# Edge-count products ahead of the weight transposes in a graph-attention kernel

### Which function is being tuned?

```python
h_src = nfeats[src]; h_dst = nfeats[dst]
e = h_src @ attn_w[0, :64] + h_dst @ attn_w[0, 64:] + attn_b[0]
e = jnp.where(e >= 0, e, 0.2 * e)
m = h_src @ proj_w[:, :64].T + efeats @ proj_w[:, 64:].T
e_max = segment_max(e, dst)
e_exp = jnp.exp(e - e_max[dst])
alpha = e_exp / segment_sum(e_exp, dst)[dst]
z = segment_sum(alpha[:, None] * m, dst)
out = relu(concatenate([nfeats, z], axis=1) @ apply_w.T + apply_b)
result = layernorm(nfeats + out)
```

### What does the change do?

PE's products with `above_last` and `holds` move ahead of the weight transposes, and the product for the first-edge row moves ahead of the projection product. `above_last` is stored as bf16, with a bf16 column of ones, and has a semaphore of its own. DVE's copies of the transposed weights come behind the search, and its copy of `edge_w` behind the copy of the first-edge row.

```diff
--- before.py
+++ after.py
@@ -165,7 +165,8 @@
         dst_rows = sb_early("dst_rows", [RQ, RE])
         prev_i = sb_early("prev_i", [RQ, 1], I32)
         prev_f = sb_early("prev_f", [RQ, 1])
-        above_last = sb_early("above_last", [RQ, NWP])
+        above_last = sb_early("above_last", [RQ, NWP], BF16)
+        ones_col16 = sb_early("ones_col16", [RQ, 1], BF16)
         holds = sb_early("holds", [RQ, NWP])
         below = sb_early("below", [WC, RE])
         count_in_row = sb_early("count_in_row", [WC, 5])
@@ -299,6 +300,7 @@
         s_a2t = sem("s_a2t")
         s_ew = sem("s_ew")
         s_holds = sem("s_holds")
+        s_above = sem("s_above")
         s_rows = sem("s_rows")
         s_local = sem("s_local")
         s_local16 = sem("s_local16")
@@ -728,24 +730,25 @@
 
         @block.tensor
         def _(pe):
+            pe.wait_ge(s_above, 1)
+            for c in range(5):
+                nc.tensor.matmul(bank[2][0:WC, c:c + 1], above_last[:, c * WC:(c + 1) * WC], ones_col16[:],
+                                 start=True, stop=True)
+            pe.wait_ge(s_holds, 1)
+            for c in range(5):
+                nc.tensor.matmul(bank[3 + c][0:WC, 0:RE], holds[:, c * WC:(c + 1) * WC], dst_rows[:],
+                                 start=True, stop=True).then_inc(s_rows, 1)
             pe.wait_ge(s_ident, 2)
             pe.wait_ge(s_weights[4], 16)
             nc.tensor.transpose(bank[0][0:F, 0:F], a2_sb[:], ident[0:F, 0:F])
             pe.wait_ge(s_weights[5], 16)
             pe.wait_ge(s_weights[6], 16)
             nc.tensor.transpose(bank[0][:, 64:128], a1_twice[:], ident[0:F, 0:F]).then_inc(s_wt, 1)
+            pe.wait_ge(s_first_diag, 1)
+            nc.tensor.matmul(across_ps, across_ones, first_diag, start=True, stop=True).then_inc(s_first_row, 1)
             pe.wait_ge(s_a2t, 1)
             pe.wait_ge(s_weights[3], 16)
             nc.tensor.matmul(bank[1][0:FV, 0:F], proj_sb[:], a2_t[:], start=True, stop=True).then_inc(s_ew, 1)
-            pe.wait_ge(s_holds, 1)
-            for c in range(5):
-                nc.tensor.matmul(bank[2][0:WC, c:c + 1], above_last[:, c * WC:(c + 1) * WC], ones_col[0:RQ, :],
-                                 start=True, stop=True)
-            for c in range(5):
-                nc.tensor.matmul(bank[3 + c][0:WC, 0:RE], holds[:, c * WC:(c + 1) * WC], dst_rows[:],
-                                 start=True, stop=True).then_inc(s_rows, 1)
-            pe.wait_ge(s_first_diag, 1)
-            nc.tensor.matmul(across_ps, across_ones, first_diag, start=True, stop=True).then_inc(s_first_row, 1)
             pe.wait_ge(s_srcf, 1)
             for c in range(4):
                 nc.tensor.transpose(bank[1][:, c * WC:(c + 1) * WC], win_src[:, c, :], ident[0:WC, 0:WC])
@@ -919,6 +922,7 @@
             nc.vector.memset(edge_w[:], 0.0)
             nc.vector.memset(attn_dst[:], 0.0).then_inc(s_pad, 1)
             nc.vector.memset(ones_col[:], 1.0)
+            nc.vector.memset(ones_col16[:], 1.0)
             dve.wait_ge(s_iota, 1)
             nc.vector.tensor_copy(ident[:], iota_i[:, 0:P]).then_inc(s_ident, 1)
             dve.wait_ge(s_ident, 1)
@@ -935,7 +939,8 @@
             nc.vector.tensor_copy(dst_rows[:], dst_rows_i[:])
             done(nc.vector.tensor_copy(prev_f[:], prev_i[:]))
 
-            nc.vector.tensor_scalar(above_last[:], starts[0:RQ, :], dst_rows[:, RE - 1:RE], None, ALU.is_gt)
+            nc.vector.tensor_scalar(above_last[:], starts[0:RQ, :], dst_rows[:, RE - 1:RE], None, ALU.is_gt
+                                    ).then_inc(s_above, 1)
             done(nc.vector.tensor_scalar(holds[:], starts[0:RQ, :], prev_f[:], None, ALU.is_gt))
             nc.vector.tensor_tensor(holds[:], holds[:], above_last[:], ALU.subtract).then_inc(s_holds, 1)
             nc.vector.memset(ones3[:], 1.0)
@@ -943,11 +948,6 @@
             nc.vector.memset(same[:, :, 0:1], 0.0)
             nc.vector.memset(same[:, :, P:P + 1], 0.0)
             done(nc.vector.memset(node_w[:], 0.0))
-            dve.wait_ge(s_wt, 1)
-            nc.vector.tensor_copy(a2_t[:], bank[0][0:F, 0:F]).then_inc(s_a2t, 1)
-            nc.vector.tensor_copy(node_w[0:F, 0:F], bank[0][0:F, 64:128])
-            nc.vector.tensor_copy(node_w[F:P, F:2 * F], bank[0][F:P, 64:128])
-
             for c in range(5):
                 dve.wait_ge(s_rows, c + 1)
                 done(nc.vector.tensor_scalar(below[:], bank[3 + c][0:WC, 0:RE], base[0:WC, c:c + 1], None, ALU.is_lt,
@@ -963,15 +963,19 @@
                 last = nc.vector.tensor_scalar(first_diag[:, c * WC:(c + 1) * WC], ident[0:WC, 0:WC],
                                                first_edge[:, c:c + 1], None, ALU.mult)
             last.then_inc(s_first_diag, 1)
-
-            dve.wait_ge(s_ew, 1)
-            dve.wait_ge(s_weights[7], 16)
-            nc.vector.tensor_copy(edge_w[:, 0:F], bank[1][0:FV, 0:F])
-
+            dve.wait_ge(s_wt, 1)
+            nc.vector.tensor_copy(a2_t[:], bank[0][0:F, 0:F]).then_inc(s_a2t, 1)
+            nc.vector.tensor_copy(node_w[0:F, 0:F], bank[0][0:F, 64:128])
+            nc.vector.tensor_copy(node_w[F:P, F:2 * F], bank[0][F:P, 64:128])
             dve.wait_ge(s_first_row, 1)
             nc.vector.tensor_scalar(start_row[:], across_ps[0:1, :], float(N_EDGES - P), None, ALU.min
                                     ).then_inc(s_start_row, 1)
             nc.vector.tensor_copy(first_row[:], across_ps)
+
+            dve.wait_ge(s_ew, 1)
+            dve.wait_ge(s_weights[7], 16)
+            nc.vector.tensor_copy(edge_w[:, 0:F], bank[1][0:FV, 0:F])
+
             dve.wait_ge(s_weights[10], 16)
             done(nc.vector.tensor_copy(bias_hi[:], bias_f[:]))
             done(nc.vector.tensor_tensor(bias_rest[:], bias_f[:], bias_hi[:], ALU.subtract))
```

### Where does the old version spend its time?

The page is one execution under the profiler, slowest core; times in us unless marked ns, Lnnn a source line. Parts: engine busy times, 40 slices in busy tenths (PEclk is TensorE's granted clock), DMA queues, the critical chain, the costliest instruction groups (busy, mean ns, idle before and its releaser), DMA issues.

```text
span 682.1 us, 18375 instructions
## 1 busy us (share of the span) xinstructions
PE 601.6 (88%) x5196; PEld 542.4 (80%) x5196; DVE 600.5 (88%) x3045; ACT 440.0 (65%) x1267; POOL 469.7 (69%) x481
## 2 busy tenths in 40 slices
PE   5167699999999999999999999999999999998850
PEld 2056688898888899899988898988999899997640
DVE  4456488999999999999999999999999999999982
ACT  0012115787777777777777777777778778777671
POOL 0677777777777777777777777777777777776001
PEclk9559899999999999999999999999999999998885
DMA  3264334666666666666666666665666666663121
GB/s 97 48 147 80 75 75 95 151 158 142 157 137 159 143 148 163 143 147 161 147 143 155 147 145 151 158 150 138 149 162 151 142 155 158 145 151 77 40 56 51
DMA packets 200062, 88.66 MB, mean 130 GB/s; under 512 B 79843, under 2 KB 192567, under 8 KB 199960
## 3 DMA queue, kind: packets, MB, share of 16 engines
q1 hardware_dynamic: 184920, 72.07, 42.5%
q0 software_dynamic: 15040, 15.40, 12.1%
HBM read 61.51 MB, written 25.91 MB: 128 GB/s over the span
## 4 chain that ended last, share of the span: by engine, by line
POOL 47%; DVE 19%; issue 17%; PE 9%; ACT 3%; DMA 2%; POOLq 1%; SPq 0%; DVEq 0%
POOL v_sb L586 46%; DVE hot L1227 4%; DVE stats L1260 4%; DVE r_sb L1243 2%; ACT out_sb L686 2%; DVE y L1270 2%; PE bank L825 2%; PE bank L771 2%; PE bank L829 1%; PE bank L776 1%; PE bank L810 1%; DMA v_sb<-in_x,src_now 1%; PE bank L745 1%; PE bank L814 1%; POOL win_src_i L569 1%
## 5 line engine op out<-in xcount | busy, mean ns | idle before, releaser
L586 POOL DMA_INDIRECT v_sb<-in_x,src_now x448 | 447.2, 998 | 136.7 <-issue 136.3
L686 ACT ACTIVATE out_sb<-r_sb,shift,rstd 112x64 f32<-112x64 f32 x880 | 302.4, 429 | 1.8 <-DVE shift L1219 1.8
L663 ACT COPY vt_sb<-bank 96x512 f32<-96x512 f32 x112 | 65.2, 582 | 209.7 <-PE bank L814 206.7
L825 PE MATMUL bank<-node_w,xt_sb 128*112 128x128 f32 x896 | 183.3, 287 | 0.0
L829 PE MATMUL bank<-y,hot 128*112 128x128 f32 x896 | 173.9, 276 | 7.1 <-DVE hot L1227 6.9
L825 PEld LDWEIGHTS bank<-node_w,xt_sb 128*112 128x112 f32 x896 | 128.2, 179 | 25.7 <-issue 25.7
L1260 DVE BATCH_NORM_STATS2 stats<-r_sb 112x6 f32<-112x64 f32 x896 | 145.6, 205 | 1.0
L829 PEld LDWEIGHTS bank<-y,hot 128*112 128x112 f32 x896 | 130.0, 179 | 8.5 <-DVE hot L1227 8.5
L771 PE MATMUL bank<-edge_w,vt_sb 96*128 96x128 f32 x896 | 121.7, 279 | 11.0 <-ACT xt_sb L665 9.1
L1227 DVE TENSOR_SCALAR hot<-order,pair_col,alpha 128x112 f32<-128x112 f32 x448 | 123.9, 346 | 0.3
L771 PEld LDWEIGHTS bank<-edge_w,vt_sb 96*128 96x128 f32 x896 | 110.5, 194 | 14.7 <-ACT xt_sb L665 11.9
(11 more groups left out here) (246 smaller groups left out, 504.4 us busy)
## 6 DMA issues: line engine op xcount, KB each, us to landing
x_sb<-in_x SPq DMA_DIRECT2D x111, 224.0 KB
out<-out_sb SPq DMA_DIRECT2D x111, 224.0 KB
pair_b<-pair_scratch SPq DMA_DIRECT2D x112, 112.0 KB
v_sb<-in_edge_attr SPq DMA_DIRECT2D x448, 16.0 KB
v_sb<-in_x,src_now POOLq DMA_INDIRECT x448
dst_rows_i<-in_dst SPq DMA_DIRECT2D x1, 195.3 KB
local_scratch<-local SPq DMA_DIRECT2D x1, 120.0 KB, 2.1
pair_scratch<-pair SPq DMA_DIRECT2D x1, 120.0 KB, 2.2
```

The costliest lines, as they stand in the source:

```text
L586: pool.indirect_dma_start(out=v_sb[:, j % VRING, w, 0:F], out_offset=None, in_=x, in_offset=bass.IndirectOffsetOnAxis(ap=src_now[:, j // 6 ...
L686: last = nc.scalar.activation(out_sb[:, slot, b, :], r_sb[:, (j - 13) % 4, b, :], ACT.Identity, bias=shift[:, (j - 13) % 4, b:b + 1], scal ...
L825: nc.tensor.matmul(h[0:PW, at:at + 2 * F], xt_sb[:, (j - 9) % RING, w, :], node_w[:], start=False, stop=False)
```

### What were the times without the change?

| what | value |
|---|---|
| median of 3 runs (lowest, highest) | 684.39 us (679.68, 687.17) |
| the profiled execution: its time, its span | 683.68 us, 682.1 us |
| PE busy | 601.6 us (88%) |
| DVE busy | 600.5 us (88%) |
| ACT (ScalarE) busy | 440.0 us (65%) |
| POOL busy | 469.7 us (69%) |
| start of POOL's first gather (L569), and its wait for DVE's `start_i` | 18.55 us, 16.23 us |

### Faster or slower?

Change in run time: -0.47%.

| | before | after |
|---|---|---|
| median (lowest, highest), 20 runs of each | 682.93 us (678.51, 688.02) | 680.37 us (676.86, 683.18) |
| ratio to before, 95% interval | | 0.9953, 0.9931 to 0.9975 |
| the profiled execution: its time, its span | 683.68 us, 682.1 us | 682.44 us, 680.8 us |

By the ratio the change saves 0.47%, 3.2 us, with an interval of 1.7 to 4.7 us; the two medians differ by 2.6 us, which lies inside it. Executions of one kernel lie up to 9.5 us apart, so the two profiled executions (1.3 us apart in span) do not measure the saving; they show where the work went.

The account below looks back on a forecast made before the run. The prediction took GpSimd's gathers, which wait for start_i, to pace the run: 684.4 us before, less 2.9 us from an earlier start_i, gives 681.5 us, range 677.5 to 685.5.

Parts of the forecast that it names:

- What start_i gains, the end of the program gains: GpSimd's 448 gathers of x rows: all wait for start_i, then pace the run, so about 2.9 us earlier shortens the program equally.
- The start of the row products: PE's products with the destination rows: start at about 7.3 us instead of 10.2, so start_i comes about 2.9 us earlier.
- the passes themselves stay as long: PE's ten passes of the row products: keep their 6.38 us, since their columns stay the same.
- A size that was off without harm: PE's count products with above_last: five bf16 passes at 0.17 us each, about 0.85 us, done by about 7.05, ahead of holds.
- The copies put off: DVE's three weight copies move into its wait for the first-row product, edge_w into slack; neither delays the gathers.
- The way to end slower: Gathers meet other DMA traffic: mean from 998 to 1,020 ns costs 9.9 us, time 691.4 us; slower by over 1%: 0.03.

### Why was the prediction mostly right, and where a step missed?

The prediction was 681.5 us, 2.9 us less than before; measured were 680.37 us in the median and a saving of 3.2 us (0.9953, 0.9931 to 0.9975). The sum began with 684.4 us, the median of three runs; over 20 runs the kernel before took 682.93 us. The range given, 677.5 to 685.5 us, would also have held a time with no saving at all, so the time alone does not bear out the mechanism; the runs with parts of the change and with stalls do.

**The main cause is that GpSimd's gathers start earlier.** GpSimd cannot gather before DVE has found the first edge of every block (`start_i`), and the 448 gathers of x rows that follow take about 1.3 us each with their issue, one after the other. Before the change, PE's products for the search stood in program order behind weight transposes and a weight product that waits for a copy by DVE, and started at 10.19 us though their input was ready at 7.25. Afterwards they start at 7.44 us, at once behind their input; `start_i` came at 14.57 us instead of 18.09, the first gather of x rows at 27.44 instead of 31.08. When only DVE's weight copies were put back ahead of the search, `start_i` went back to 18.50 us and the time to a ratio of 0.9994 (0.9966 to 1.0023), with everything else still changed.

**"What start_i gains, the end of the program gains" held within the noise**, 3.52 us in a pair of traces against a saving of 3.2 us (1.7 to 4.7). That GpSimd paces the run was read from the fact that between its gathers it waits for issue alone. A stall of 10.65 us put between two gathers at step 30 of the 112 steps raised the time by 1.35% or 9.2 us, and a stall of 10.46 us on PE at the same step by 0.2% or 1.4 us. PE, busy for 88% of the span, is not the pace, though not far from it: between 300 and 400 us of the changed kernel it was busy for 96.70 us, and some 3 us of its stall were not made up by the end of the trace. DVE, busy for 88% too, was not stalled by itself; in the stall of PE it did 6.6 us less work within 14 us, and what that cost is part of the same 1.4 us.

**The start of the row products was right.** Expected was an advance of 2.9 us, from 10.2 to about 7.3 us; the trace before has 10.19 us in its timeline, and the trace after 7.44 us, with `above_last` 0.13 us later than in the trace before. Of the 2.75 us between the two traces the order alone brings 2.27 (with the factor still in f32 the products started at 7.92 us) and bf16 the other 0.48. In the old order, with DVE's copies where they were, bf16 alone brought 0.93 us. The new order gains nothing for `start_i` without DVE's copies behind the search, as the run with the copies put back shows (18.50 us); the copies moved with the old order of PE were not tried, since PE would then wait for a copy that waits for PE.

**The step that missed: "the passes themselves stay as long".** The ten passes of the row products took 6.50 us in the trace before and 5.73 after, with the same shapes, so `start_i` gained 3.52 us and not 2.9: 2.75 from the start and 0.77 from shorter passes. The prediction gave the passes a fixed length; the runs show one that varies, and the 0.77 us cannot be put down to the change. With PE's program identical up to that point the passes took 5.73, 6.16, 5.68 and 6.21 us in four executions, and in the old order, with bf16 alone, 5.46 us. The saving measured over 20 runs, 3.2 us, cannot tell 2.9 from 3.5.

**A size that was off without harm:** five bf16 passes were expected at 0.17 us each, the pace of the f32 passes, 0.85 us in all; they took 0.56 us. They end before `holds` is written either way, so nothing hangs on it.

**The copies put off cost nothing that is seen.** DVE copies the weights from 15.57 us on, while PE makes the product for the first-edge row, and `edge_w` at 17.95 us; the main loop's first product with it starts at 37.08 us.

**The way to end slower did not come:** gathers slowed by other DMA traffic from 998 to 1,020 ns on average. They took 1,001 ns in the trace after and, in the five runs with parts of the change or with a stall, 985 to 991 ns in the four taken on one chip and 998 ns in the one taken on another.

### What carries over to other kernels?

An engine runs its program in order (before the change the row products stood until 10.19 us with their input ready at 7.25), so on the chain that releases the pacing engine put the work whose inputs come first at the front, on both sides of each hand-over: moving PE's products without DVE's copies saved nothing that could be measured (a ratio of 0.9994). Ask first which engine never waits for another; here 3.5 us ahead of its first gather saved 3.2 us of the run (1.7 to 4.7), while ten microseconds in the middle of a busier engine's work cost 1.4 us (4.5 at most). An effect of half a per cent is read from the trace at the point where it arises; the totals of single executions scatter by more.

### What did the runs show of the hardware that was not expected?

The same ten passes (125 rows x 96 columns of weights, 400 columns moved, f32) can change their rate by a factor of two while they run. The weight loads that stand apart in PE's timeline, before the change and then after (start, duration in us):

```profile
14.94 0.28 PEld L745 LDWEIGHTS bank<-dst_rows,holds 125*96 125x96 f32 x1 [0.38 <-issue]
15.61 0.28 PEld L745 LDWEIGHTS bank<-dst_rows,holds 125*96 125x96 f32 x1 [0.38 <-issue]
```

```profile
10.88 0.28 PEld L739 LDWEIGHTS bank<-dst_rows,holds 125*96 125x96 f32 x1 [0.38 <-issue]
11.54 0.28 PEld L739 LDWEIGHTS bank<-dst_rows,holds 125*96 125x96 f32 x1 [0.38 <-issue]
12.00 0.16 PEld L739 LDWEIGHTS bank<-dst_rows,holds 125*96 125x96 f32 x1 [0.17 <-issue]
12.33 0.16 PEld L739 LDWEIGHTS bank<-dst_rows,holds 125*96 125x96 f32 x1 [0.17 <-issue]
```

Before the change all loads shown stand 0.67 us apart; after it the spacing falls to 0.33 us at about 12 us, a ratio of two, that of the clock's two levels, 1.2 and 2.4 GHz, after PE had worked since 6.37 us with one gap of 0.51 us. The granted clock reads 1.00 for this stretch in both traces, so at the start of a trace the spacing of equal instructions is the safer reading; that the first passes ran at the lower level is inferred from it. The Trainium skill (TensorE: Matmul & The Clock Gate, "Part 1: The HAM clock gate") says that the low rate is the default, that activity lifts it, and that the moment varies from run to run. The traces agree: the ten passes took 5.46 to 6.50 us in the seven kernels traced, 5.68 to 6.21 where PE's program was the same.
